# Gates applied before the scatter, and gathers that add into x1, in a conditional FFN and mixture-of-experts kernel

## What was changed

Four things are changed. The transposes that make `x1` and the products that make `z` accumulate in the same PSUM bank; statistics are read from PSUM, and ScalarE writes the normalized rows to SBUF (`zs`); `gamma` and `beta` are then applied by VectorE on pairs of tiles. The gates are computed for each group (`gts`), and ScalarE scales two copies of the rows with them (`gx`), one for each chosen expert, ahead of the scatter. A gather adds into `x1` in the DMA itself (`compute_op`), the second one of a tile (`gat2`) after the first has landed; `cmb` is gone, and a store waits for both gathers. `ORDER` has the stages in new places.

```diff
 # ORDER, the last lines
-gat 6 3 | add 7 15 | cmb 6 2 | cmb 6 3 | bst 2 7 | out 6 2 | out 6 3
+y 7 11 | gat 6 3 | add 7 9 | out 7 3 | out 6 0 | y 7 12 | gat2 6 0 | gat2 6 1 | gat2 6 2 | y 7 13 | y 7 14
+bst 2 6 | add 7 10 | add 7 11 | add 7 12 | bst 2 7 | add 7 13 | add 7 14 | y 7 15 | out 6 1 | add 7 15
+gat2 6 3 | out 6 2 | out 6 3
...
 # store (SyncE)
-                    sp.wait_ge(dve_cmb, ring_no(g, t) + 1)
+                    k = ring_no(g, t)
+                    sp.wait_ge(gathered[k % GRING], 32 * (k // GRING + 1))
...
 # x1_ (TensorE)
-                            last = tr(col[half][:, (t % 2) * D + k * P:(t % 2) * D + (k + 1) * P],
-                                      x1T[:, k, tile_of(t)], ident)
+                            last = mm(col[half][:, (t % 2) * D + k * P:(t % 2) * D + (k + 1) * P],
+                                      x1T[:, k, tile_of(t)], ident, start=(t % 2 == 0 and k == 0), stop=False,
+                                      is_transpose=True, skip_group_check=True)
...
 # z_ (TensorE)
-                        mm(here, flat(oh_lang[g % 2][:, PAIR * t:PAIR * (t + 1), :]), tabs[:, 0:D], start=True,
-                           stop=False)
-                        last = mm(here, aT[:, t, :], w2_sb[g % 2][:, t, :], start=False, stop=True)
+                        mm(here, flat(oh_lang[g % 2][:, PAIR * t:PAIR * (t + 1), :]), tabs[:, 0:D], start=False,
+                           stop=False, skip_group_check=True)
+                        last = mm(here, aT[:, t, :], w2_sb[g % 2][:, t, :], start=False, stop=True,
+                                  skip_group_check=True)
...
 # gb_ (TensorE)
-                mm(col[t % 2][:, :], flat(oh_lang[g % 2][:, PAIR * t:PAIR * (t + 1), :]), tabs[:, D:3 * D], start=True,
-                   stop=True).then_inc(mm_gb, 1)
+                half, beta = i // 2, i % 2
+                if half == 0:
+                    pe.wait_ge(act_zs, TILES * g + 2 * beta + 2)
+                elif beta:
+                    pe.wait_ge(dve_xn, HALVES * g + 1)
+                else:
+                    pe.wait_ge(dve_xc, HALVES * g + 1)
+                for t in (2 * half, 2 * half + 1):
+                    last = mm(col[beta][:, (t % 2) * D:(t % 2 + 1) * D],
+                              flat(oh_lang[g % 2][:, PAIR * t:PAIR * (t + 1), :]),
+                              tabs[:, (1 + beta) * D:(2 + beta) * D], start=True, stop=True)
+                last.then_inc(mm_gb, 1)
...
 # ScalarE, new
+                fn(xn[g % 2][:, t, :], col[t // 2][:, (t % 2) * D:(t % 2 + 1) * D], ACT.Identity, bias=nbias[:, t:t + 1],
+                   scale=rstd[:, t:t + 1]).then_inc(act_zs, 1)
...
+            def gated(g, c):
+                if c == 0:
+                    act.wait_ge(dve_gates, nth(g))
+                    if g != SPARSE[0]:
+                        act.wait_ge(scattered[(g - 1) % 2], scatter_no(g - 1))
+                else:
+                    act.wait_ge(mm_xnT, K2 * (g + 1))
+                    act.wait_ge(act_gx, HALVES * nth(g) - 1)
+                for t in range(TILES):
+                    last = fn((xg1, xn[g % 2])[c][:, t, :], xn[g % 2][:, t, :], ACT.Copy,
+                              scale=gates[:, c, g * TILES + t:g * TILES + t + 1])
+                last.then_inc(act_gx, 1)
...
 # scatter (GpSimd)
+                    pool.wait_ge(act_gx, HALVES * nth(g))
...
-                        in_=xn[g % 2][:, t, :], in_offset=None).then_inc(scattered[g % 2], 16)
+                        in_=(xg1, xn[g % 2])[c][:, t, :], in_offset=None).then_inc(scattered[g % 2], 16)
...
 # gather (GpSimd)
-                if k >= GRING:
-                    pool.wait_ge(dve_cmb, k - GRING + 1)
-                for c in range(2):
-                    at = c, slice(g * TILES + t, g * TILES + t + 1)
-                    nc.gpsimd.indirect_dma_start(
-                        out=ga[k % GRING][:, c, :], out_offset=None, in_=yg[p][:, :],
-                        in_offset=bass.IndirectOffsetOnAxis(ap=yidx[:, at[0], at[1]], axis=0)
-                        ).then_inc(gathered[k % GRING], 16)
+                if c == 0:
+                    pool.wait_ge(act_x1, HALVES * (g + 1))
+                if c == 1 or k >= GRING:
+                    pool.wait_ge(gathered[k % GRING], 32 * (k // GRING) + 16 * c)
+                at = slice(g * TILES + t, g * TILES + t + 1)
+                nc.gpsimd.indirect_dma_start(
+                    out=x1[:, g, t, :], out_offset=None, in_=yg[p][:, :],
+                    in_offset=bass.IndirectOffsetOnAxis(ap=yidx[:, c, at], axis=0), compute_op=ALU.add
+                    ).then_inc(gathered[k % GRING], 16)
...
 # z_ (VectorE)
-                    tt(flat(z[:, tiles, :]), col[half][:, :], flat(x1[:, g, tiles, :]), ALU.add).then_inc(dve_z, 1)
-                    dve.wait_ge(dve_z, HALVES * g + half + 1)
-                    for t in (2 * half, 2 * half + 1):
-                        nc.vector.bn_stats(stats[:, t, :], z[:, t, :]).then_inc(dve_stats, 1)
+                for t in range(TILES):
+                    dve.wait_ge(mm_z, HALVES * g + t // 2 + 1)
+                    nc.vector.bn_stats(stats[:, t, :], col[t // 2][:, (t % 2) * D:(t % 2 + 1) * D]).then_inc(dve_stats, 1)
...
 # gb_ (VectorE)
-                stt(to, to, mean[:, t:t + 1], col[t % 2][:, 0:D], ALU.subtract, ALU.mult).then_inc(dve_xc, 1)
...
-                stt(to, to, rstd[:, t:t + 1], col[t % 2][:, D:2 * D], ALU.mult, ALU.add).then_inc(dve_xn, 1)
+                    tt(to, to, col[1][:, :], ALU.add).then_inc(dve_xn, 1)
+                else:
+                    dve.wait_ge(act_zs, TILES * g + 2 * half + 2)
+                    tt(to, to, col[0][:, :], ALU.mult).then_inc(dve_xc, 1)
...
 # combine (VectorE), removed
-                stt(own, ga[k % GRING][:, 0, :], gates[:, 0, g * TILES + t:g * TILES + t + 1], own, ALU.mult, ALU.add
-                    ).then_inc(dve_half, 1)
-                dve.wait_ge(dve_half, k + 1)
-                stt(own, ga[k % GRING][:, 1, :], gates[:, 1, g * TILES + t:g * TILES + t + 1], own, ALU.mult, ALU.add
-                    ).then_inc(dve_cmb, 1)
```

More of the change, by code:

```diff
@@ L64 @@
 ORDER = """
[L65 to L104, removed]
@@ new lines @@
+ad 0 1 | ad 0 2 | ad 0 3 | x1T 0 | aT 0 | x1 0 | ohc 1 | z 0 | ohc 2 | ad 1 0 | h0 1 0 | ld2 0 | nb 0 | zs 0
+ohl 1 | we 0 | ld_rest | h0 1 1 | gb 0 0 | ldx 1 | h0T 1 | gb 0 1 | ad 1 1 | gb 0 2 | we 1 | ad 1 2 | ad 1 3
+x1T 1 | ldw 1 | ohl 2 | gb 0 3 | we 2 | xnT 0 | aT 1 | x1 1 | lgT 0 | ad 2 0 | split 0 | zs 1 | ad 2 1 | ld_we
+z 1 | nb 1 | ad 2 2 | ld2 1 | ldw 2 | h0 2 0 | ltri | h0 2 1 | gb 1 0 | gb 1 1 | gb 1 2 | ohc 3 | y 0 0 | ohc 4
+gb 1 3 | ldx 2 | ldw 3 | h0T 2 | lg 0 | xnT 1 | x1T 2 | exp 0 | ldx 3 | ldw 4 | we 3 | ad 2 3 | gate 0 | ld2 2
@@ new lines @@
+h0 3 0 | lgT 1 | aT 2 | ad 3 0 | exp 1 | lg 1 | x1 2 | h0 3 1 | gts 1 | ohl 3 | z 2 | y 0 1 | add 0 0 | nb 2
+ad 3 1 | gx 1 0 | h0T 3 | zs 2 | rank 1 | add 0 1 | scat 1 0 | y 0 2 | y 0 3 | gb 2 0 | ad 3 2 | gx 1 1 | gb 2 1
+x1T 3 | gb 2 2 | ohc 5 | zero 0 | gb 2 3 | ad 3 3 | y 0 4 | xnT 2 | aT 3 | lgT 2 | scat 1 1 | add 0 2 | add 0 3
+exp 2 | x1 3 | ldw 5 | scat 1 2 | ldx 4 | lg 2 | gts 2 | scat 1 3 | h0 4 0 | z 3 | h0 4 1 | ad 4 0 | scat 2 0
+ld2 3 | scat 2 1 | zs 3 | y 0 5 | ldx 5 | nb 3 | ldw 6 | add 0 4 | y 0 6 | ld2 4 | gx 2 0 | ad 4 1 | ldx 6
@@ new lines @@
+gx 2 1 | ad 4 2 | rank 2 | ld2 5 | add 0 5 | ohl 4 | gb 3 0 | y 0 7 | ld2 6 | gb 3 1 | h0T 4 | y 0 8 | zero 1
+zero 2 | gb 3 2 | ad 4 3 | gb 3 3 | bld 0 0 | x1T 4 | scat 2 2 | add 0 6 | add 0 7 | xnT 3 | y 0 9 | add 0 8
+lgT 3 | x1 4 | scat 2 3 | exp 3 | aT 4 | lg 3 | gx 3 0 | ad 5 0 | bld 0 1 | ohc 6 | ad 5 1 | gts 3 | add 0 9
+out 0 0 | ad 5 2 | gx 3 1 | h0 5 0 | z 4 | bld 0 2 | h0 5 1 | ohl 5 | bld 0 3 | zs 4 | rank 3 | scat 3 0 | nb 4
+y 0 10 | y 0 11 | gb 4 0 | ldw 7 | gb 4 1 | h0T 5 | add 0 10 | scat 3 1 | gb 4 2 | ad 5 3 | add 0 11 | add 0 12
@@ new lines @@
+y 0 12 | scat 3 2 | gb 4 3 | add 0 13 | count 0 | x1T 5 | ohc 7 | add 0 14 | bld 0 4 | y 0 13 | scat 3 3 | xnT 4
+y 0 14 | lgT 4 | bld 0 5 | y 0 15 | lg 4 | bld 0 6 | ad 6 0 | x1 5 | aT 5 | add 0 15 | h0 6 0 | z 5 | ad 6 1
+bT 0 0 | ad 6 2 | ereg 0 0 | exp 4 | h0 6 1 | bT 0 1 | gts 4 | by 0 0 | ad 6 3 | nb 5 | h0T 6 | bld 0 7 | gx 4 0
+zs 5 | bT 0 2 | bst 0 0 | ldx 7 | out 0 1 | by 0 1 | x1T 6 | gb 5 0 | bT 0 3 | ohl 6 | gb 5 1 | bst 0 1 | by 0 2
+scat 4 0 | scat 4 1 | bld 0 8 | rank 4 | bT 0 4 | by 0 3 | bld 0 9 | gx 4 1 | gb 5 2 | gb 5 3 | bst 0 2
@@ new lines @@
+bld 0 10 | scat 4 2 | aT 6 | out 0 2 | bT 0 5 | out 0 3 | xnT 5 | by 0 4 | lgT 5 | ycal 0 | bT 0 6 | bld 0 11
+x1 6 | scat 4 3 | lg 5 | by 0 5 | ad 7 0 | bT 0 7 | ohl 7 | z 6 | by 0 6 | bst 0 3 | bT 0 8 | rank 5 | nb 6
+gts 5 | scat 5 0 | ad 7 1 | bld 0 12 | ld2 7 | ad 7 2 | bst 0 4 | exp 5 | bst 0 5 | zs 6 | h0 7 0 | bld 0 13
+gx 5 0 | by 0 7 | gb 6 0 | gx 5 1 | bT 0 9 | gb 6 1 | by 0 8 | bst 0 6 | h0 7 1 | bT 0 10 | scat 5 1 | ad 7 3
```

(137 more changed lines are left out.)

77 lines of the change are left out of this document (33 added, 44 removed).

## What the kernel has to compute

```python
# layer 0
h = einsum('bsd,bdh->bsh', x, W[cat]) + b[cat]
x1 = x + tanh(h @ weight @ aux_weight1 @ aux_weight2 + bias)
# layer 1: adapter, layer norm with gamma and beta of the language
h = relu(x1 @ W1[lang] + b1[lang])
z = x1 + h @ W2[lang] + b2[lang]
xn = (z - mean(z)) * rsqrt(var(z) + 1e-5) * gamma[lang] + beta[lang]
# router and experts
probs = softmax(xn @ router_w.T + router_b)
top_p, top_i = top_k(probs, 2)
w = top_p / (sum(top_p) + 1e-10)
out = w[0] * (xn @ We[top_i[0]]) + w[1] * (xn @ We[top_i[1]])
out = out / clip(sum(w), 1e-10) * (1 + sum(w) * 1e-10)
result = x1 + out
```

## Where the time went without the edit

| what | value |
|---|---|
| median of 3 runs | 289.98 us (289.21 to 291.75) |
| the profiled execution: time, span | 289.43 us, 287.6 us |
| TensorE busy | 253.3 us (88%) |
| VectorE busy | 214.6 us (75%) |
| GpSimd busy | 134.6 us (47%) |
| ScalarE busy | 115.1 us (40%) |
| chain that ended last, by engine | TensorE 51%, VectorE 32%, issue 5%, DMA 5% |

### Profiler output for the unedited kernel

One profiled execution on the slowest core, in us unless ns is written; L12 is line 12 of the kernel. 1 busy time (PEld: TensorE's weight loads), 2 busy tenths in 40 slices (PEclk: granted clock), 3 DMA queues, 4 the chain that ended last, 5 costly groups with the idle time before them and its releaser, 6 DMA issues.

```text
span 287.6 us, 6437 instructions
## 1 busy us (share of the span) xinstructions
PE 253.3 (88%) x1918; PEld 199.6 (69%) x1918; DVE 214.6 (75%) x643; ACT 115.1 (40%) x258; POOL 134.6 (47%) x147
## 2 busy tenths in 40 slices
...
GB/s 206 379 319 332 316 359 346 235 296 157 117 104 151 254 55 149 185 352 161 183 338 252 196 235 229 148 167 148 212 270 303 297 309 283 301 267 298 214 188 100
DMA packets 49305, 67.65 MB, mean 235 GB/s; under 512 B 6756, under 2 KB 36196, under 8 KB 49272
## 3 DMA queue, kind: packets, MB, share of 16 engines
...
HBM read 44.55 MB, written 22.68 MB: 234 GB/s over the span
## 4 chain that ended last, share of the span: by engine, by line
PE 51%; DVE 32%; issue 5%; DMA 5%; SPq 2%; ACT 2%; POOL 1%; DVEq 0%; ACTq 0%; POOLq 0%
PE bank L485 6%; DVE x L1237 5%; PE bank L671 5%; PE bank L673 4%; PE bank L672 4%; PE bank L652 3%; PE bank L557 3%; PE bank L698 3%; PE bank L700 3%; PE bank L699 3%; DMA xg<-xn,xidx 2%; DVE xn L1042 2%; DMA w_cat<-L0W 2%; DVE xd_lo L1204 2%; DVE hT_lo L996 2%
## 5 line engine op out<-in xcount | busy, mean ns | idle before, releaser
L919 POOL DMA_INDIRECT xg<-xn,xidx x48 | 47.3, 985 | 39.2 <-DVE xidx L1097 27.7
L937 POOL DMA_INDIRECT w_cat<-yg,yidx x48 | 47.2, 984 | 15.9 <-issue 13.1
L671 PE MATMUL bank<-we_hi,xd_hi 128*128 x138 | 41.4, 300 | 3.1 <-DVE xd_lo L1204 3.0
L673 PE MATMUL bank<-we_hi,xd_lo 128*128 x138 | 38.9, 282 | 0.0
L672 PE MATMUL bank<-we_lo,xd_hi 128*128 x138 | 38.8, 281 | 0.0
L485 PE MATMUL bank<-w_cat,xT_sb 128*64 128x256 f32 x256 | 34.7, 392 | 0.0
L900 POOL TENSOR_TENSOR x1T<-x1T,xT_sb 128x512 f32<-128x512 f32 x15 | 19.0, 1283 | 33.2 <-ACT x1T L781 33.2
L1237 DVE SCALAR_TENSOR_TENSOR x<-bank,gate_all,x 128x256 f32<-128x256 f32 x64 | 30.8, 482 | 3.9 <-PE bank L700 2.0
L909 POOL TENSOR_TENSOR rstd<-moments,minus_half 128x4 f32<-128x4 f32 x8 | 8.3, 1039 | 54.2 <-DVE moments L1032 54.2
L840 ACT ACTIVATE y_sb<-bank 128x512 f32<-128x512 f32 (+1 forms) x36 | 20.9, 579 | 30.7 <-PE bank L673 30.0
L1204 DVE TENSOR_TENSOR xd_lo<-bank,xd_hi 128x512 fp32r<-128x512 f32 (+1 forms) x36 | 23.8, 665 | 10.9 <-ACT xd_hi L827 10.8
...
## 6 DMA issues: line engine op xcount, KB each, us to landing
...
```

What stands on the lines that cost most here:

```text
L671: mm(here, hi, w_hi, start=(c == 0), stop=False)
L673: last = mm(here, lo, w_hi, start=False, stop=(c == K2 - 1))
L919: nc.gpsimd.indirect_dma_start(out=xg[:, :], out_offset=bass.IndirectOffsetOnAxis(ap=xidx[:, g, c, t:t + 1], axis=0), in_=xn[g % 2][:, t, ...
L937: nc.gpsimd.indirect_dma_start(out=ga[k % GRING][:, c, :], out_offset=None, in_=yg[p][:, :], in_offset=bass.IndirectOffsetOnAxis(ap=yidx[: ...
```

## Measured

Run time went up by 11.9%.

| | before | after |
|---|---|---|
| median | 290.38 us (289.21 to 291.75, 4 runs) | 324.37 us (324.06 to 325.76, 4 runs) |
| profiled execution: span | 287.6 us | 322.7 us |
| TensorE, VectorE busy | 253.3, 214.6 us | 253.4, 177.3 us |
| ScalarE, GpSimd busy | 115.1, 134.6 us | 147.6, 162.3 us |

The changed kernel is slower: ratio 1.119, 95% interval 1.113 to 1.125, or 34.0 us. (Runs of the kernel before were taken again beside the changed one, so its median differs a little from the one ahead.) Medians and ratios leave out the few runs that fell into a slower state of the chip. VectorE lost the 37 us that the change takes off it, and the kernel got longer by nearly as much.

What follows compares the result with a forecast made beforehand. TensorE was taken as busiest overall, with VectorE and GpSimd's gathers binding the end; 290 us less 3 behind the last gather and 2.5 from waits gave near 284.5 us, range 277 to 293 us.

Steps and rivals of the forecast that it cites:

- GpSimd binds the end as well: From 214 to 279.4 us: GpSimd's 48 gathers run back to back, 1.25 us each, so not all of VectorE's 23 us returns.
- the sum 290 - 3 - 2.5: Whole kernel: 290 us less 3 behind the last gather and 2.5 from waits, near 284.5 us.
- The way to the other side: Gather pairs: second waits for first, GpSimd stalls 0.3 us on 24 pairs, later scatters; about 295 us; slower by over 1%: 0.24.
- Gathers start when the first part's results are stored: Start of the final gather stream, 214 us: gathers still start once the first part's results are stored.
- a few us per part: Scatters of each part: they wait for exp, gates and scaled copies, a latency of a few us per part.
- VectorE loses nearly 40 us: VectorE, whole kernel: weighted adds, a sum and half-width passes go; nearly 40 us less work, 23 of them at the end.
- about 3 us come back behind the last gather: From last gather to kernel end, 8.2 us: two VectorE passes and the queue for VectorE go, about 3 us saved.
- 2 or 3 us from waits of GpSimd and TensorE: GpSimd's waits for VectorE in the gather stretch and TensorE's waits ahead of it: perhaps another 2 or 3 us saved.
- at most 48 us, and it has room: ScalarE: 80 added passes of 256 columns, at most 48 us at 0.598 us per 512-column copy, which it has room for.
- The clock of 0.89 in the last 48 us: Last 48 us: clock fell to 0.89, TensorE busy 34.25 us and VectorE 38.94, marking where removing VectorE work pays.

## Looking back

### Why the prediction was wrong

The main cause of the measured 34 us is the adding gather, which holds GpSimd 1.546 us instead of 0.984 us. GpSimd issued 48 gathers all but back to back at the end of the kernel before already, so nothing hid the difference: 48 x 0.6 us from one gather to the next make 29 us, of which 25 us reached the end. With plain gathers in the changed kernel the time fell from 324.4 to 299.3 us (25.1 us), and with adding gathers as the only change of the kernel before it rose from 290.1 to 315.6 us (25.5 us).

- **GpSimd binds the end as well; its gathers run back to back, 1.25 us each, and their number stays 48: the step that failed.** The engine was the right one, and the count too. But 1.25 us was carried over from the plain transfer to the adding one, where it is 1.85 us; the sum 290 - 3 - 2.5 has no term for it. With the measured interval, the same step gives 279.4 + 29 = 308 us for the end of the stream alone. In the changed kernel the row of an adding gather spans 1.546 us, while the gather lands 4.1 us (median) after its issue, and with half the columns the span stays at 1.552 us: it is not the time in which the data move. The Trainium skill, "Perfetto Trace Analysis", section "DMA Instruction — SWDGE (GPSIMD)", says that the reported end is that of generating descriptors; the trace agrees as far as it can.
- **The way to the other side: second gathers wait until the first has landed, and adding ones land later, about 295 us.** Right direction, wrong mechanism and too small. GpSimd waited 0.6 us in all for a landing, not 0.3 us on each of 24 pairs. The landing hardly changed: 4.6 us in the median against 4.5 us with adding as the only change of the kernel before, 4.1 us with adding against 4.2 us without in the changed kernel. What grew was GpSimd's own work on every one of the 48.
- **Gathers start when the first part's results are stored, as before; the scatters come "a few us per part" later, because they wait for the scaled copies.** The first gather waited 13.1 us for those results and started at 216.1 us; in the kernel before it followed the scatters without a wait, at 214.0 us. The last scatters of the three parts, in which the rows go to the experts, came 11.0, 2.5 and 13.8 us later. In the third part (group 6) ScalarE's scaled copies ended at 220.6 us, and all eight scatters came behind the first gathers, where two had: six more at about 1.27 us. Together that is 9.7 us, by which the stream still ended later with plain gathers, and that kernel took 9 us more than the one before: this is the rest of the loss. No run parts the gates, the scaled copies and the new places of the stages in it.
- **VectorE loses nearly 40 us; about 3 us come back behind the last gather and 2 or 3 us from waits of GpSimd and TensorE.** The first half is right, 214.6 to 177.3 us. Behind the last gather the kernel before took 8.2 us to its end, the changed one 6.6 us, and the changed one with plain gathers 8.2 us again. GpSimd's waits for VectorE at the gathers fell from 2.5 to 0.3 us, in a stream that got longer by itself. TensorE gave nothing back: by 200 us it had done 176.5 us of work, against 184.0 before, with 20.7 us less VectorE work in that stretch and 21.6 us more on ScalarE. Its waits for VectorE in that stretch did fall, from 7.8 to 4.9 us, but those for ScalarE rose from 0.3 to 4.1 us, those for loads from 7.7 to 9.0 us, and new are 1.2 us for GpSimd and 3.8 us at two of the adapter's products for which the profile shows no releaser. With half the gathers left out of both kernels, the changed one took 291.8 us and the one before 282.5 us, TensorE's last instruction 8.5 us later. In the measured 34 us this second loss doesn't show at the end, since TensorE was done 33 us ahead of GpSimd. Which part of the change put TensorE behind is not settled: ScalarE's new passes stand on the path to the next products, and the stages have new places, but no run parts the two.
- **ScalarE "at most 48 us, and it has room".** 36 us were added for the normalized and the scaled rows. The room was there on average only. VectorE waited 31.2 us for ScalarE's copies of the experts' inputs, where it had waited 10.8 us before, so ScalarE answers later, or VectorE asks earlier; what that cost isn't shown.
- **The clock of 0.89 in the last 48 us as a sign of the place to gain.** That is a mean: the granted clock was 1.00 up to 272 us, 0.84 from there to 280 us, where TensorE did its last 3.6 us of work, and 0.50 (the lower level, 1.2 of 2.4 GHz) behind it. Little of TensorE's time was lost to it.
